# A four-layer graph network: layer 0's summing matmuls in three pieces, and layer 2's gate sum with the activations as weights

### What does this kernel compute?

```python
h = relu(layernorm(x))
# layer 0: degree-normalised sum over edges with weights, @ W0, + b, layer norm, gelu
msg = (h @ W0)[src] * (dinv[src] * w * dinv[dst])[:, None]
x = x + gelu(norm(segment_sum(msg, dst) + self_loop + b0))
h = relu(layernorm(x))
x = x + gcn(h) + h @ W_lin + b_lin                      # layer 1
h = relu(layernorm(x))
gate = sigmoid(edge_attr_16 @ W_edge + b_edge)[:, 0]    # layer 2
xp = h @ W_node.T + b_node
summed = segment_sum(gate[:, None] * xp[dst], src)
x = x + summed / maximum(count(src), 1)[:, None]
h = relu(layernorm(x))
x = x + sage(relu(sage(h)))                             # layers 3 and 4
```

### Which lines change?

Layer 0: `sum_pair` is cut in three pieces (9, 8 and 8 of the 25 node groups). The pieces of pair k-1 run behind the second, third and fourth batch of pair k, and the projection of pair k-2 behind the first batch of pair k; VectorE reads sums and projections accordingly.

Layer 2: blocks are turned in units of eight, into two PSUM banks. ScalarE alone copies them. The 64 activation columns of a tile are the weights now, and 512 columns of turned gates are streamed through them, one half of the unit into partitions 0 to 63 of a bank, the other into partitions 64 to 127. The sums so come out turned, and are projected without `turns`; the division by the count follows the projection. VectorE sums the gates themselves for the bias term (`gate_part`), with two additions of 128 x 1600 f32 per tile, and a 25-block product `sum_added` is put in once, for rows that another path may have added.

```diff
@@ -58,8 +58,10 @@
 
 RING = 6
 GATE_RING = 5
+
 HI_GROUPS = [(h, min(4, HIS - h)) for h in range(0, HIS, 4)]
-PER_BANK = 7
+UNITS = [HI_GROUPS[u:u + 2] for u in range(0, len(HI_GROUPS), 2)]
+N_UNITS = len(UNITS)
 
 f32, bf16, f16, i32 = mybir.dt.float32, mybir.dt.bfloat16, mybir.dt.float16, mybir.dt.int32
 ALU = mybir.AluOpType
...
@@ -169,7 +173,7 @@
         acc = [pair[:, 0, :], pair[:, 1, :]]
         turn = [pair[:, 2, :], pair[:, 3, :]]
         proj = [pair[:, 4, :], pair[:, 5, :]]
-        turning = [pair[:, 4, :], pair[:, 5, :], sums[:, :]]
+        turning = [[pair[:, 4, :], pair[:, 5, :]], [sums[:, :], planes[:, :, :].rearrange("p f j -> p (f j)").bitcast(f32)]]
 
         cleared = sem("cleared")
         dst_loaded = sem("dst_loaded")
...
@@ -337,7 +343,8 @@
                 sp.wait_ge(gate_sent[r], 16 * len(BATCHES[r::SENDING]))
             for o in range(T):
                 if o >= GATE_RING:
-                    sp.wait_ge(gate_turned, N_GROUPS * (o - GATE_RING + 1))
+                    sp.wait_ge(gate_turned, N_UNITS * (o - GATE_RING + 1))
+                    sp.wait_ge(gates_added, o - GATE_RING + 1)
                 sp.dma_start(gate_in[:, o % GATE_RING, 0:width(o), :].rearrange("p j h -> p (j h)"),
                              gate_table[o, :, 0:width(o) * HIS]).then_inc(gates_in[o % GATE_RING], 16)
             counts(1, 3)
...
@@ -601,16 +605,21 @@
                 if l in COUNTED:
                     split()
                 elif l == 2:
-                    for g in range(0, T * N_GROUPS, 2):
-                        o, (h, n) = g // N_GROUPS, HI_GROUPS[g % N_GROUPS]
-                        act.wait_ge(gate_turned, g + 1)
-                        if g >= 4:
-                            act.wait_ge(gate_summed, g - 3)
-                        act.copy(turned_g[0:width(o), g % 4, 0:n * P], turning[g % 3][0:width(o), 0:n * P]).then_inc(turned_read[0], 1)
-                for q in range(NQ if l else 0):
+                    for u in range(T * N_UNITS):
+                        o, groups = u // N_UNITS, UNITS[u % N_UNITS]
+                        act.wait_ge(gate_turned, u + 1)
+                        if u >= 3:
+                            act.wait_ge(gate_summed, u - 2)
+                        for side, (h, n) in enumerate(groups):
+                            act.copy(turned_g[0:width(o), u % 3, side, 0:n * P], turning[u % 2][side][0:width(o), 0:n * P])\
+                               .then_inc(turned_read, 1)
+                    act.wait_ge(gate_summed, T * N_UNITS)
+                    for u in range(0, N_UNITS, 2):
+                        act.copy(summed_t[:, u, :], pair[:, u, :]).then_inc(summed_read[0], 1)
+                for q in range(NQ if l in TURNED else 0):
                     n = NQ * (l - 1) + q
                     w = min(4, T - 4 * q) * P
-                    act.wait_ge(turned, n + 1)
+                    act.wait_ge(turned, NQ * TURNED[l] + q + 1)
                     if n >= 2:
                         act.wait_ge(projected, n - 1)
                     act.copy(tht[:, n % 2, 0:w], turn[n % 2][:, 0:w]).then_inc(tht_ready, 1)
...
@@ -830,14 +840,10 @@
                 if i < 6:
                     continue
                 make(i)
-                if i == 7:
-                    take_sums(0)
-                if i == 8:
-                    take_projected(0)
-                if b == 2 and k >= 2:
-                    take_sums(k - 1)
-                if b == 3 and k >= 2:
-                    take_projected(k - 1)
+                if b == 0 and k >= 2:
+                    take_sums(k - 2)
+                if b == 1 and k >= 2:
+                    take_projected(k - 2)
             take_sums(PAIRS - 2)
             take_projected(PAIRS - 2)
             take_sums(PAIRS - 1)
...
@@ -905,36 +911,43 @@
                     counted_layers += 1
                     dve.wait_ge(counts_read, counted_layers * T)
                 elif l == 2:
-                    dve.memset(TH[:, :, F - 1:F], 1.0).then_inc(h_ready, 1)
-                    for g in range(1, T * N_GROUPS, 2):
-                        o, (h, n) = g // N_GROUPS, HI_GROUPS[g % N_GROUPS]
-                        dve.wait_ge(gate_turned, g + 1)
-                        if g >= 4:
-                            dve.wait_ge(gate_summed, g - 3)
-                        dve.tensor_copy(turned_g[0:width(o), g % 4, 0:n * P], turning[g % 3][0:width(o), 0:n * P])\
-                           .then_inc(turned_read[1], 1)
+                    dve.sem_inc(h_ready, 1)
+                    dve.memset(agg[:, :, 0:F], 0.0).then_inc(added_ready, 1)
                     link(dve.tensor_reduce(agg[:, :, F], cnt_part[:, :, :].rearrange("p j h -> p h j"), AX.X, ALU.add))
-                    dve.wait_ge(gate_summed, T * N_GROUPS)
-                    for at in range(0, T, PER_BANK):
-                        n = min(PER_BANK, T - at)
-                        here = pair[:, at // PER_BANK, 0:n * (F + 1)].rearrange("p (t f) -> p t f", f=F + 1)
-                        dve.tensor_copy(agg[:, at:at + n, 0:F], here[:, :, 1:F + 1])
-                        ins = dve.tensor_copy(agg[:, at:at + n, F + 1], here[:, :, 0])
-                    link(ins)
-                    dve.sem_inc(gate_read, 1)
+                    link(dve.memset(gate_part[:, :, :], 0.0))
+                    for o in range(T):
+                        here = gate_in[:, o % GATE_RING, 0:width(o), :]
+                        half = P // 2
+                        dve.wait_ge(gates_in[o % GATE_RING], 16 * (o // GATE_RING + 1))
+                        if width(o) > half:
+                            link(dve.tensor_tensor(gate_part[:, :, :], gate_part[:, :, :], here[:, half:P, :], ALU.add))
+                        rest = min(half, width(o))
+                        dve.tensor_tensor(gate_part[:, 0:rest, :], gate_part[:, 0:rest, :], here[:, 0:rest, :], ALU.add)\
+                           .then_inc(gates_added, 1)
+                        dve.wait_ge(gates_added, o + 1)
+                    link(dve.tensor_reduce(agg[:, :, F + 1], gate_part[:, :, :].rearrange("p j h -> p h j"), AX.X, ALU.add))
                 dve.wait_ge(corrected, l + 2)
 
                 if l == 2:
+                    link(dve.tensor_tensor(agg[:, :, F:F + 2], agg[:, :, F:F + 2], added_sums[:, :, :], ALU.add))
                     link(dve.tensor_scalar(icnt[:, 1, :], agg[:, :, F], 1.0, None, ALU.max))
                     link(dve.reciprocal(icnt[:, 1, :], icnt[:, 1, :]))
-                    link(dve.tensor_tensor(TH[:, :, F], agg[:, :, F + 1], icnt[:, 1, :], ALU.mult))
-                for q in range(NQ):
+                    link(dve.tensor_tensor(agg[:, :, F + 1], agg[:, :, F + 1], icnt[:, 1, :], ALU.mult))
+                    link(dve.tensor_tensor(U[:, :, :], bias[:, 7, :].unsqueeze(1).to_broadcast([P, T, F]),
+                                           rows(agg[:, :, F + 1]), ALU.mult))
+                    link(dve.tensor_tensor(X[:, :, :], X[:, :, :], U[:, :, :], ALU.add))
+                    dve.wait_ge(gate_summed, T * N_UNITS)
+                    for u in range(1, N_UNITS, 2):
+                        n = min(8, HIS - 8 * u)
+                        dve.tensor_copy(summed_t[0:P if n > 4 else F, u, 0:min(n, 4) * P], pair[0:P if n > 4 else F, u, 0:min(n, 4) * P])\
+                           .then_inc(summed_read[1], 1)
+                for q in range(NQ if l in TURNED else 0):
                     a, b = 4 * q, min(T, 4 * q + 4)
                     if l == 1:
                         link(dve.tensor_tensor(U[:, a:b, :], agg[:, a:b, 0:F], V[:, a:b, :], ALU.add))
                         total, scale = U[:, a:b, :], dinv[:, l, a:b]
                     else:
-                        total, scale = agg[:, a:b, 0:F], icnt[:, 1 if l == 2 else 0, a:b]
+                        total, scale = agg[:, a:b, 0:F], icnt[:, 0, a:b]
                     dve.tensor_tensor(TH[:, a:b, 0:F], total, rows(scale), ALU.mult).then_inc(th_ready, 1)
 
                 for q in range(NQ):
...
@@ -943,7 +956,7 @@
                     dve.wait_ge(projected, n + 1)
                     came = proj[n % 2][:, 0:(b - a) * F].rearrange("p (t f) -> p t f", f=F)
                     if l == 2:
-                        dve.tensor_tensor(X[:, a:b, :], X[:, a:b, :], came, ALU.add).then_inc(proj_read, 1)
+                        dve.tensor_tensor(U[:, a:b, :], came, rows(icnt[:, 1, a:b]), ALU.mult).then_inc(proj_read, 1)
                     else:
                         dve.tensor_tensor(U[:, a:b, :], came,
                                           bias[:, {1: 1, 3: 2, 4: 3}[l], :].unsqueeze(1).to_broadcast([P, b - a, F]),
...
@@ -1001,19 +1014,24 @@
                                                 start=(step == 0), stop=(step == 2), skip_group_check=True)
                     ins.then_inc(group_done, 1)
 
-            def sum_pair(k):
+            PIECES = ((0, 9), (9, 17), (17, HIS))
+
+            def sum_pair(k, piece):
 
```

(138 more changed lines are left out.)

3 lines of the change are left out of this document (1 added, 2 removed).

### Where does the old version spend its time?

One profiled execution on the slowest core, in us unless ns is written; L12 is line 12 of the kernel. 1 busy time (PEld: TensorE's weight loads), 2 busy tenths in 40 slices (PEclk: granted clock), 3 DMA queues, 4 the chain that ended last, 5 costly groups with the idle time before them and its releaser, 6 DMA issues.

```text
span 1052.2 us, 31756 instructions
## 1 busy us (share of the span) xinstructions
PE 745.7 (71%) x14344; PEld 687.3 (65%) x14344; DVE 650.1 (62%) x1016; ACT 378.8 (36%) x1064; POOL 53.6 (5%) x37
## 2 busy tenths in 40 slices
PE   0130155777777777877734776799999998599797
PEld 0130144666666666656634776799999997599797
DVE  6999698977678787778658998322222224512313
ACT  0101274677666876766722001222222221201101
POOL 0500660000000000000000000000000000000000
PEclk9999976989887888898866998899999995599899
DMA  9701482334335353335452885355555700198491
GB/s 210 181 0 59 150 276 99 143 144 152 136 144 190 145 191 143 145 144 190 167 203 78 289 301 221 109 204 188 188 199 209 280 28 0 64 377 323 152 401 54
DMA packets 53220, 180.92 MB, mean 172 GB/s; under 512 B 12460, under 2 KB 25004, under 8 KB 49372
## 3 DMA queue, kind: packets, MB, share of 16 engines
q1 hardware_dynamic: 46324, 172.78, 45.2%
q0 software_dynamic: 1600, 4.92, 1.6%
q10 hardware_dynamic: 5160, 1.19, 0.7%
HBM read 113.94 MB, written 64.93 MB: 170 GB/s over the span
## 4 chain that ended last, share of the span: by engine, by line
PE 52%; DVE 33%; ACT 7%; issue 6%; DMA 2%; POOL 0%; SPq 0%; POOLq 0%; ACTq 0%; DVEq 0%
PE pair L1086 13%; PE pair L1062 11%; PE sums L1015 8%; PE pair L998 7%; DVE onehot L776 5%; PE pair L1075 5%; DVE onehot L773 4%; DVE onehot L696 3%; PE sums L1075 3%; PE pair L1119 2%; DVE sent_rows L866 2%; DVE sent_rows L863 2%; ACT sent_rows L576 2%; ACT dense_rows L577 2%; ACT dense_rows L579 2%
## 5 line engine op out<-in xcount | busy, mean ns | idle before, releaser
L998 PE MATMUL pair<-onehot 64*128 64x52 bf16 (+1 forms) x9375 | 200.7, 198 | 100.2 <-issue 51.3
L998 PEld LDWEIGHTS pair<-onehot 64*128 64x128 bf16 x9375 | 178.8, 101 | 123.0 <-issue 63.7
L1062 PE MATMUL pair<-onehot,windows 128*128 128x192 bf16 (+1 forms) x1875 | 168.8, 253 | 62.4 <-DVE onehot L894 48.8
L1062 PEld LDWEIGHTS pair<-onehot,windows 128*128 128x128 bf16 (+1 forms) x1875 | 165.0, 149 | 66.2 <-DVE onehot L894 49.3
L576 ACT CAST sent_rows<-pair 128x250 bf16<-128x250 f32 (+2 forms) x298 | 152.2, 511 | 124.4 <-PE pair L998 123.9
L1086 PE MATMUL pair<-onehot,sent_rows 128*128 128x65 f32 (+1 forms) x1250 | 162.7, 272 | 0.0
L577 ACT COPY dense_rows<-pair 128x250 f32<-128x250 f32 (+2 forms) x298 | 161.3, 542 | 0.0
L1086 PEld LDWEIGHTS pair<-onehot,sent_rows 128*128 128x128 f32 (+1 forms) x1250 | 157.8, 197 | 1.2 <-issue 0.9
L579 ACT COPY dense_rows<-pair 128x250 f32<-128x250 f32 (+2 forms) x298 | 157.8, 530 | 0.0
L776 DVE TENSOR_TENSOR onehot<-onehot,fld 128x832 bf16<-128x832 bf16 (+2 forms) x300 | 153.7, 580 | 0.0
L773 DVE TENSOR_TENSOR onehot<-fld,iota_b 128x4096 bf16<-128x4096 bf16 (+2 forms) x50 | 113.4, 2268 | 0.0
(11 more groups left out here) (145 smaller groups left out, 655.9 us busy)
## 6 DMA issues: line engine op xcount, KB each, us to landing
windows<-count_table SPq DMA_DIRECT2D x72, 800.0 KB, 6.3
gate_table<-dense_rows SPq DMA_DIRECT2D x48, 800.0 KB, 4.7
dense_rows<-gate_table SPq DMA_DIRECT2D x24, 1600.0 KB, 6.8
count_table<-sent_rows SPq DMA_DIRECT2D x48, 400.0 KB, 2.5
dense_rows<-in_edge_attr SPq DMA_DIRECT2D x2, 1414.0 KB
dense_rows<-in_edge_attr SPq DMA_DIRECT2D x2, 1407.0 KB
edge_table<-windows SPq DMA_DIRECT2D x1, 2418.0 KB, 7.2
windows<-count_table SPq DMA_DIRECT2D x3, 331.2 KB, 5.2
```

The lines of the kernel that those rows point to most:

```text
L998: ins = pe.matmul(pair[:, 2 * (g % 3) + half, col:col + (hi - lo) * COLS], oh_lo[rows, i % 2, at + c, :], made[rows, i % 2, at + c, lo:hi, ...
L1062: ins = pe.matmul(acc[m % 2][0:width(o), 0:3 * F], cnt_in[:, m % RING, 0:width(o), t], parts[:, t, :, :].rearrange("p x f -> p (x f)"), st ...
```

### How fast was the old version?

| what | before |
|---|---|
| time, median of 3 (lowest to highest) | 1050.08 us (1046.11 to 1054.94) |
| the profiled execution, its time / its span | 1053.93 us / 1052.2 us |
| busy: TensorE matmul / its weight load | 745.7 us (71%) / 687.3 us (65%) |
| busy: VectorE / ScalarE | 650.1 us (62%) / 378.8 us (36%) |
| mean granted TensorE clock | 0.885 |
| layer 0's summing matmuls (L1015), first and last start | 181.0 us and 535.6 us |
| 200 to 225 us: TensorE, VectorE, ScalarE busy, granted clock | 18.56, 18.73, 18.21 us, 1.00 |
| 400 to 425 us: the same | 18.75, 16.43, 15.94 us, 0.84 |
| 700 to 725 us: the same | 25.00, 7.21, 5.22 us, 1.00 |
| 875 to 900 us: the same | 18.59, 12.11, 4.10 us, 0.50 |
| 675 to 825 us: share of the DMA engines busy, rate | 0.55 to 0.57, 198 to 205 GB/s |

### Faster or slower?

Faster: a run takes 6.9% less time than it did.

The changed kernel takes 979.06 us as the median of 4 runs (978.6 to 984.27); the kernel before took 1052.51 us beside it (1046.11 to 1061.77). The ratio is 0.9306, with a 95% interval of 0.9239 to 0.9373: 7% faster. The profiled executions have spans of 1052.2 us and 982.9 us.

| stretch, us | before | after | difference |
|---|---|---|---|
| start to layer 0's first sum | 181.0 | 179.9 | -1.1 |
| layer 0, first to last start of a summing matmul | 354.6 | 329.6 | -25.0 |
| to the first turned gate of layer 2 | 127.5 | 131.1 | +3.6 |
| layer 2, first turned gate to the last sum | 214.7 | 179.5 | -35.2 |
| to the first product of layer 3 | 32.3 | 21.8 | -10.5 |

A forecast was written before the change was run, and what follows sets the result against it. Both changed stages were taken as bound by TensorE, or nearly. From 1050 us, minus 15 (layer 0), minus 36 (layer 2's units), plus 4 (added product), minus 7 (end of layer 2) gave 996 us, range 972 to 1028 us.

The forecast's parts named there:

- A unit of layer 2: Layer 2's gates: eight blocks take 1.9 to 2.2 us instead of 2.64 us; 30 to 50 us less over the tiles.
- The added product: Layer 2: the one product put in besides the units costs 4 us.
- the two terms: Layer 2's gates: 36 us less for units of eight blocks, 4 us more for the added product.
- The end of layer 2: Behind layer 2's gates: turns (0.85 us a quarter) and agg copies leave the chain, about 7 us less.
- Layer 0: Layer 0's summing stage: pieces of about 2.2 us fit into slack from starved engines, 15 us less over the stage.
- The clock: Danger named: denser TensorE work is granted a lower clock, as at 0.50 after layer 2, eating layer 0's gain.
- The strongest way to the other side: Layer 2's halves don't overlap (unit 2.6 us), lower clock eats layer 0's gain: 1056 us; chance of slower 0.04.

### Why the prediction held, and which terms were off

The forecast was 996 us with a range of 972 to 1028 us; the changed kernel took 979.06 us, against 1052.51 us before. The direction was right, and so was the mechanism of the larger part, in layer 2. In layer 0 the right change was priced by a partly wrong mechanism and sized too small. In two places errors cancelled, as is said below.

**The main cause.** The largest share of the gain is in layer 2, 45.7 of the 69.3 us by which the profiled spans differ: 35.2 us in the stretch where gates are turned and summed (214.7 us to 179.5 us), and 10.5 us behind it. What makes the new form pay is that two products with 64 weight columns each run in both halves of TensorE's columns at the same time. With both products put in the same half, and the rest as in the changed kernel, the four records of a unit took 1.86 us in place of 1.01 us, the stretch 244.6 us, and the kernel 1050.32 us, as much as before the change. The Trainium skill, on its page TensorEngine Tiling (Array Packing), in the section Performance Considerations, names this very exchange for a streamed operand of 64 columns, "Stationary-Streaming Swap + Column Tiling", with a factor of two for the tiling. This case's trace agrees nearly: the factor is 1.84 (1.86 us over 1.01 us). And the runs show that here the exchange without the second half loses 30 us.

**A unit of layer 2.** I had taken 1.9 to 2.2 us for eight blocks in place of 2.64 us, from what layer 0's products of 256 columns took when their halves alternate. It measured 2.11 us (1.10 us of turning, 1.01 us of summing). The added product was sized at 4 us and took 3.6 us. These two sizes were right. That the stretch gained 35.2 us where the two terms gave 32 us is partly luck, as the sum left out two things. Each tile has 25 blocks, and the one left over became dearer: 0.31 us before, 0.67 us now, 9 us over the tiles. A whole tile went from 8.26 us to 7.00 us at full clock, which is 31.5 us over 25 tiles and 27.9 us after the added product. The other 7.3 us lie at the ends of the stretch, some 5 us of them, by estimate, in the old kernel's last 10 us, which ran at a clock of 0.50; in the changed kernel the clock was still 1.00 there. ScalarE, now alone with the copies, did not bound the stretch: TensorE was busy for 25.00 of 25 us in the windows from 650 to 800 us.

**The end of layer 2.** The step said that dropping the turns and the copies into `agg` gives about 7 us. The stretch from the last sum to layer 3's first product went from 32.3 us to 21.8 us, 10.5 us. The mechanism was right and the size too small. Before, copies and division took 4.0 us behind the last sum (877.8 us), and turns and projections in turn 15.4 us at a clock of 0.50 (5.6 us of it turns). I had counted the turns, and too little for the rest: in the changed kernel most of the projecting has left the chain as well, where VectorE's scaling and adding now sets the pace. With layer 2's part alone this stretch also took 21.8 us.

**Layer 0.** The step said that during the undivided 6.2 us sum ScalarE and VectorE run out of buffers, that TensorE then waits for them, and that pieces win half to all of 2.4 us a pair, 15 us in the sum. The stage gained 25.0 us, 2.3 us for each of 11 pairs. With the pieces alone it gained 27.4 us (354.6 us to 327.2 us), and with the sum made one piece again it was back at 354.2 us and the kernel at 1009.13 us. So it is the cutting that gains, and this term, 10 us too small, is the largest miss.

That ScalarE runs dry in the undivided sum was right: it idled 4.72 us behind an undivided sum and 1.27 us behind a piece. That TensorE then pays for it was wrong. Its waits for ScalarE and VectorE rose, from 28.4 us before (32.8 us with one piece) to 38.4 us. What fell is its idle time in which nothing visible was waited for, 48.7 us before, 43.2 us with one piece, 25.9 us with three. All 20 of TensorE's gaps above 1 us with one piece ended 1.2 to 1.6 us after a packet of the instruction queue had landed, so the loading of its program is the likely cause; no run tested it. The size was missed by a wrong reading of the same gaps: a gap of 1.97 us in the builds was taken for a place where records are missing, and booked as work, so that TensorE's own work came to 29.6 us a pair. The page has 9375 of these matmuls, which is all that the program issues, so the gap was idle time. TensorE was busy for 273.8 of the stage's 354.6 us, some 24 us a pair, and the room to gain was larger than 2.4 us. (A slip of counting changes little: 44 batches, 6 to 49, lie between the first and the last sum, and 354.6 us over 44 are 8.1 us each and not 7.9 us.)

**The clock.** The prediction gave the clock only as a danger: that denser work would be granted less. The opposite came. In layer 0 (200 to 500 us) the mean granted clock rose from 0.86 to 0.93. All three kernels with pieces had 0.93 or 0.94 and all three with the sum undivided, and no idle work added, 0.85 or 0.86. The level fell from 1.00 to 0.50 (2.4 to 1.2 GHz) behind waits; with the sum in one piece it did so behind 2 us of which TensorE was busy for 0.48 us. The Trainium skill, page TensorE: Matmul & The Clock Gate, section HAM oscillation — how this bites in real kernels, describes such a fall behind waits; the traces agree in kind. How much of layer 0's gain is the clock's is bounded and not settled. With the sum undivided and idle products to keep TensorE busy the clock was 0.95, and the stage still took 368.0 us, for 49 us of added work. From two sizes of that filler I estimate that at most about 16 of the 24.6 us between one piece and three come from the clock. Of the pairs that ran at a clock of 0.98 or more, the five with pieces were 2.0 us shorter on average than the three with an undivided sum, which is most of what a pair gained.

**What nothing foresaw.** Between the layers the changed kernel lost 3.6 us: its last projection of layer 1 ran at half clock throughout, 14.4 us from first turn to last product (617.3 to 631.7 us), where the kernel before regained full clock after 6.8 us. The strongest way to the other side, halves that don't overlap and a lower clock, was forecast at 1056 us, and the kernel with both products in one half took 1050.3 us. That the two are close is luck. A unit was to stay at 2.6 us and took 2.96 us (1.10 and 1.86), and layer 0's gain was to be eaten by the clock and stayed (334.6 us at 0.93).

### What carries over to other kernels?

Where a streamed operand has some 64 columns and the weights 128, exchange them only if two products can then run in the two column halves; check it by the distance between records, since one half alone was slower than the old form. A long run of one kind of work on an engine can be worth cutting and spreading, even when the total of work stays the same: here pieces of about 2 us between the batches in place of 6.2 us once a pair gained 25 us. Before you name the cause, ask what the engine that bounds the stage waited for, and not only which engine ran dry: here the waits for the others rose and the unexplained idle time fell. Ask of such a cut also what it does to the clock: with the matmuls evenly spread, TensorE had full clock more of the time (0.93 against 0.86).

### What did the runs show of the hardware that was not expected?

- TensorE can stay at half clock for long though it has no gap. In one execution, with layer 0's part alone, the start of layer 2 ran so from 637.9 us to about 657.4 us, with TensorE busy for all of 638 to 657 us; in the kernel before the same start had full clock after 3.2 us. Its chain of waits shows both levels, four turned blocks in 0.85 us and then 0.49 us, eight records of sums in 1.60 us and then 0.84 us:

```profile
652.33 1.60 PE pair L1087 x8
653.93 0.85 PE sums L1076 x4
...
657.99 0.84 PE pair L1087 x8
658.83 0.49 PE sums L1076 x4
```

- Idle products that raised the clock of layer 0 from 0.85 to 0.95 bought nothing: the kernel was 15 us slower with 24 of them at a place than without (1024.5 us against 1009.1 us).
- TensorE's idle time can follow the loading of its program. A packet of 16 KB on the instruction queue stands for about 128 matmuls and their weight loads, and in layer 0 of the kernel before 23 of 28 gaps above 1 us, 40.4 us together, ended 1.2 to 1.6 us after one had landed. The profile calls such a gap "issue".
